# Final scaling of the first pair moved into the following units, and operand low parts divided anew between VectorE and GpSimd

## What was changed

Unit 7's final work of the first pair is no longer done there ahead of and at the evacuation. Unit 7 now only adds its part to `acc`, like any other unit. The scaling by `gb` and the addition of `x1` (loaded into `xb`) follow: tiles 0 and 1 on GpSimd and 2 and 3 on VectorE at the end of unit 7, tiles 4 and 5 on VectorE at the end of unit 8, tiles 6 and 7 at the end of unit 9. The second pair gets other memory for half of its accumulator (`acc2`). In unit 15 the pre-scaling on GpSimd stays; its first four reloads are issued ahead of the load of W2's parts, and the last four tiles' additions are all on VectorE.

Of the second pair's operands, the low parts of 0, 1 and 3 go from VectorE to GpSimd, that of 5 from GpSimd to VectorE, and VectorE makes those of 2 and 5 after its fourth evacuation. The four sums 3, 4, 2, 6 stand at other places. ScalarE makes the high part of 5 ahead of the hidden parts of batch 1, and that of 4 between the batches. Of the first pair's operands, the low parts of 0 and 1 stand behind the last attention products.

```diff
+        acc2 = put("acc2", [P, TT, D], F32, r_c + 2 * CB)
...
-        B_ORDER = ((0, 1, B12, 5, 3, 2, 4, 6), (0, 1, 3, 2, 4, 5, 6))
-        B_DVE = ((0, 1, B12, 5, 3, 2), (0, 1, 3, 2))
-        B_POOL = ((4, 6), (4, 5, 6))
+        B_ORDER = ((0, 1, B12, 5, 3, 2, 4, 6), (0, 1, 3, 2, 5, 4, 6))
+        B_DVE = ((0, 1, B12, 5, 3, 2), (2, 5))
+        B_POOL = ((4, 6), (0, 1, 3, 4, 6))
...
+        FIN_POOL = (0, 1)
+        FIN_DVE = ((2, 3), (4, 5), (6, 7))
... SyncE
+            def load_xb0(k):
+
+                if k < 2:
+                    sp.wait_ge(xt_full, 2 * TT)
+                elif k - 2 in FIN_POOL:
+                    sp.wait_ge(fin_pool, 2 * (k - 1))
+                else:
+                    sp.wait_ge(fin_dve, 2 * (k - 3))
+                b, t = 1 - k // TT, k % TT
+                sp.dma_start(xb[k % 2][:, :], x1_dram[b, t * P:(t + 1) * P, :]).then_inc(ld_xb[k % 2], 16)
...
+                if u == NG:
+                    for k in range(4, 6):
+                        load_xb0(k)
+                        store_out0(k - 2)
+                if u == UNITS - 1:
+                    for k in range(4):
+                        load_x1p(k)
                 if u > NG:
                     load_f2_parts(u)
...
+                if u == NG - 1:
+                    for k in range(2):
+                        load_xb0(k)
+                    for k in range(2, 4):
+                        load_xb0(k)
+                        store_out0(k - 2)
+                if u == NG + 1:
+                    for k in range(6, 8):
+                        load_xb0(k)
+                        store_out0(k - 2)
+                if u == NG + 2:
+                    for k in range(6, 8):
+                        store_out0(k)
                     load_gb(1)
-                if u % NG == NG - 1:
+                if u == UNITS - 1:
+                    for k in range(4, 2 * TT):
+                        load_x1p(k)
                     for k in range(2 * TT):
-                        load_x1p(u, k)
-                    for k in range(2 * TT):
-                        store_out(u, k)
+                        store_out1(k)
... ScalarE
-                if g == 0:
+                if g == KT - 1:
                     operand_hi(0, 1)
...
-                operands(2)
+                operands(2, 5)
                 hidden_hi(u, 1, 0)
                 hidden_hi(u, 1, 1)
+                operands(4)
                 hidden_hi(u, 0, 0)
                 hidden_hi(u, 0, 1)
                 prepare(5, 6)
-                operands(4, 5, 6)
+                operands(6)
... VectorE
-                if q == NG:
-                    dve.wait_ge(pre_done, 2 * TT)
...
-                    if t == 3 and b == NB - 1:
-                        operand_lo(0, 0)
...
-                if g == 2:
-                    operand_lo(0, 1)
             weight2_raw_lo(0)
+            operand_lo(0, 0)
+            operand_lo(0, 1)
...
-                    if u == NG:
-                        dve.wait_ge(fin_pool, TT)
-                        dve.wait_ge(fin_dve, TT)
...
+                def scale_and_add(k):
+                    i = k - 2
+                    dve.wait_ge(out_evac, 8 * (NG - 1) + k + 1)
+                    tile = acc_tile(0, k)
+                    nc.vector.tensor_tensor(tile, tile, gb_bc[:, 1 - k // TT, :], ALU.mult).then_inc(fin_dve, 1)
+                    dve.wait_ge(fin_dve, 2 * i + 1)
+                    dve.wait_ge(ld_xb[k % 2], 16 * (TT + k // 2 + 1))
+                    nc.vector.tensor_tensor(tile, tile, xb[k % 2][:, :], ALU.add).then_inc(fin_dve, 1)
...
-                        nc.vector.tensor_tensor(g1[k % 2][:, :], out_ps[t][:, :], gb_bc[:, j, :], ALU.mult).then_inc(out_evac, 1)
-                        if k % 2:
+                        if k in (2, 4):
+                            dve.wait_ge(fin_pool, 4 + k // 2)
+                        if k >= 3 and k != 4:
+                            dve.wait_ge(fin_dve, 12 + {3: 1, 5: 2, 6: 3, 7: 4}[k])
+                        nc.vector.tensor_tensor(g1[k % 2][:, :], out_ps[t][:, :], gb_bc[:, 1 - k // TT, :], ALU.mult).then_inc(out_evac, 1)
+                        if k % 2 or k >= TT:
                             add_final(k)
...
-                if u == NG - 1:
-                    operand_lo(1, 0)
-                    operand_sum(1, 3)
-                    operand_lo(1, 1)
                 u2_sum(0)
                 if tiles:
                     tile_mean()
                 u2_sum(1)
                 if u == NG - 1:
-                    operand_sum(1, 4)
+                    operand_sum(1, 3)
                 u4_sum(0)
                 u4_sum(1)
+                if u == NG - 1:
+                    operand_sum(1, 4)
...
                 if u == NG - 1:
-                    operand_lo(1, 3)
                     operand_sum(1, 2)
...
                 if u == NG - 1:
                     operand_sum(1, 6)
-                    operand_lo(1, 2)
...
                 for k in range(2 * TT):
                     evacuate(k)
+                    if u == NG - 1 and k == TT - 1:
+                        operand_lo(1, 2)
+                        operand_lo(1, 5)
+                if NG - 1 <= u <= NG + 1:
+                    for k in FIN_DVE[u - NG + 1]:
+                        scale_and_add(k)
... GpSimd
+                if u == NG - 1:
+                    for n in (0, 1, 3):
+                        operand_lo(1, n)
+                    hidden_lo()
+                    operand_lo(1, 4)
+                    operand_lo(1, 6)
+                    pool.wait_ge(ld_gb, 16)
+                    for k in FIN_POOL:
+                        tile = acc_tile(0, k)
+                        pool.wait_ge(out_evac, 8 * u + k + 1)
+                        nc.gpsimd.tensor_tensor(tile, tile, gb_bc[:, 1, :], ALU.mult).then_inc(fin_pool, 1)
+                        pool.wait_ge(fin_pool, 2 * k + 1)
+                        pool.wait_ge(ld_xb[k % 2], 16 * (TT + k // 2 + 1))
+                        nc.gpsimd.tensor_tensor(tile, tile, xb[k % 2][:, :], ALU.add).then_inc(fin_pool, 1)
```

More of the change, by code:

```diff
@@ L395, in build, with acc_tile @@
         assert [tr_at[("f2", 0, i)] % 2 for i in range(GB)] == [0, 1] and len(pj_at) % 2 == 0
+        def acc_tile(p, k):
+            if p == 0 or k < TT:
+                return acc[:, (1 - k // TT) * TT + k % TT, :]
+            return acc2[:, k % TT, :]
+        FIN_POOL = (0, 1)
+        FIN_DVE = ((2, 3), (4, 5), (6, 7))
         def prep_of(u):
@@ L545, in load_tile, with store_out0, load_x1p, store_out1 @@
                 sp.dma_start(xb[n % 2][:, :], x1_dram[b, t * P:(t + 1) * P, :]).then_inc(ld_xb[n % 2], 16)
-            def load_x1p(u, k):
-                n = 2 * TT * (u // NG) + k
+            def load_xb0(k):
[7 more added lines that the diff above has]
+                sp.dma_start(xb[k % 2][:, :], x1_dram[b, t * P:(t + 1) * P, :]).then_inc(ld_xb[k % 2], 16)
+            def store_out0(k):
+                if k in FIN_POOL:
+                    sp.wait_ge(fin_pool, 2 * (k + 1))
+                else:
+                    sp.wait_ge(fin_dve, 2 * (k - 1))
+                j, t = 1 - k // TT, k % TT
+                sp.dma_start(out[j, t * P:(t + 1) * P, :], acc_tile(0, k)).then_inc(st_out, 16)
+            def load_x1p(k):
                 if k >= 4:
-                    sp.wait_ge(pre_done, n - 3)
+                    sp.wait_ge(pre_done, k - 3)
                 else:
-                    sp.wait_ge(a_lo, a_all(prep_of(u)))
-                b, t = pair_batch(u, 1 - k // TT), k % TT
+                    sp.wait_ge(a_lo, a_all(prep_of(UNITS - 1)))
+                b, t = pair_batch(UNITS - 1, 1 - k // TT), k % TT
                 sp.dma_start(xp[k % 4][:, :], x1_dram[b, t * P:(t + 1) * P, :]).then_inc(ld_xp[k % 4], 16)
-            def store_out(u, k):
-                n = TT * (u // NG) + k // 2 + 1
-                if k % 2:
-                    sp.wait_ge(fin_dve, n)
+            def store_out1(k):
+                if k < TT and k % 2 == 0:
+                    sp.wait_ge(fin_pool, 4 + k // 2 + 1)
                 else:
-                    sp.wait_ge(fin_pool, n)
+                    sp.wait_ge(fin_dve, 12 + (k // 2 + 1 if k < TT else k - 1))
                 j, t = 1 - k // TT, k % TT
-                sp.dma_start(out[pair_batch(u, j), t * P:(t + 1) * P, :], acc[:, j * TT + t, :]).then_inc(st_out, 16)
+                sp.dma_start(out[2 + j, t * P:(t + 1) * P, :], acc_tile(1, k)).then_inc(st_out, 16)
             sp.dma_start(cs[:, :], c).then_inc(ld_c, 16)
@@ L1579, in operand_lo, with operand_done @@
                 nc.vector.tensor_tensor(bx_lo[x][:, :, :], b_source(p, n), bx_hi[x][:, :, :].bitcast(F32), ALU.subtract).then_inc(b_lo_dve, 1)
+            def operand_done(p, n):
+                if n in B_DVE[p]:
+                    dve.wait_ge(b_lo_dve, count(B_DVE, p, n))
+                else:
+                    dve.wait_ge(b_lo_pool, count(B_POOL, p, n))
```

(54 more changed lines are left out.)

## The computation

```python
mod = (_silu(c) @ wmod).reshape(4, 6, 1, -1)
sa, ca, ga, sb, cb, gb = (mod[:, i] for i in range(6))   # ga, gb kept at least 0.25 in size
h = _layernorm(x) * (1 + ca) + sa
x = x + ga * attention(h)          # 16 heads, elu+1 features, normalised, output projection
h = _layernorm(x) * (1 + cb) + sb
x = x + gb * ffn(h)                # fwht(silu(h @ W1.T) * (h @ W3.T)) @ W2.T
```

## Where the time went without the edit

| | |
|---|---|
| time, median of 3 runs | 821.93 us (821.34 to 822.23) |
| the profiled execution | 822.31 us, span 820.6 us, mean granted clock 0.981 |
| TensorE busy | 770.8 us (94%) |
| VectorE busy | 610.3 us (74%) |
| GpSimd busy | 466.1 us (57%) |
| ScalarE busy | 353.3 us (43%) |
| low TensorE clock (0.50) inside unit 7 and after | 549 to 551, 559 to 565 us |
| low clock in unit 15 | 808 to 814 us |
| spacing of matmuls in the same stream | 0.23 us at full clock, 0.43 us at 0.50 |

### Profiler output for the unedited kernel

The page is one execution under the profiler, slowest core; times in us unless marked ns, Lnnn a source line. Parts: engine busy times, 40 slices in busy tenths (PEclk is TensorE's granted clock), DMA queues, the critical chain, the costliest instruction groups (busy, mean ns, idle before and its releaser), DMA issues. The chain is left out here.

```text
span 820.6 us, 10308 instructions
## 1 busy us (share of the span) xinstructions
PE 770.8 (94%) x3429; PEld 611.9 (75%) x3429; DVE 610.3 (74%) x885; ACT 353.3 (43%) x592; POOL 466.1 (57%) x352
## 2 busy tenths in 40 slices
PE   6898999999998699999999999978999999999996
PEld 3674786786786487778888888856788888888884
DVE  5877574784787669989879778798757767766757
ACT  3646655656556345453543524332333333233220
POOL 4437427636636848727536545778663554455476
PEclk9998999999999899999999999998999999999998
DMA  8864313513652374334335224202342242241042
GB/s 243 156 171 143 122 53 105 165 52 98 195 105 65 111 193 93 92 113 80 105 75 127 74 58 102 91 14 106 74 96 72 39 100 72 34 102 52 0 154 103
DMA packets 201319, 82.17 MB, mean 100 GB/s; under 512 B 174764, under 2 KB 176816, under 8 KB 201272
## 3 DMA queue, kind: packets, MB, share of 16 engines
q1 hardware_dynamic: 184760, 77.40, 36.0%
q10 hardware_dynamic: 16512, 4.19, 2.3%
HBM read 61.61 MB, written 19.94 MB: 99 GB/s over the span
## 5 line engine op out<-in xcount | busy, mean ns | idle before, releaser
L671 PE MATMUL bank<-bx_hi,aw_hi 128*128 128x512 f32 x452 | 176.7, 391 | 4.3 <-DVE u L1811 3.2
L673 PE MATMUL bank<-bx_hi,aw_lo 128*128 128x512 f32 x452 | 176.5, 390 | 0.0
L672 PE MATMUL bank<-bx_lo,aw_hi 128*128 128x512 f32 x452 | 176.3, 390 | 0.0
L671 PE MATMUL bank<-f_hi,hd_hi 128*128 128x512 f32 x256 | 104.0, 406 | 11.2 <-DVE g L1878 6.6
L672 PE MATMUL bank<-f_lo,hd_hi 128*128 128x512 f32 x256 | 102.4, 400 | 0.0
L671 PEld LDWEIGHTS bank<-bx_hi,aw_hi 128*128 128x128 f32 x452 | 84.9, 188 | 23.4 <-issue 5.5
L673 PE MATMUL bank<-f_hi,hd_lo 128*128 128x512 f32 x256 | 102.1, 399 | 0.0
L2023 POOL TENSOR_TENSOR aw_lo<-ftr,aw_hi 128x512 fp32r<-128x512 f32 x74 | 100.5, 1372 | 0.1
L672 PEld LDWEIGHTS bank<-bx_lo,aw_hi 128*128 128x128 f32 x452 | 85.0, 188 | 18.1
L673 PEld LDWEIGHTS bank<-bx_hi,aw_lo 128*128 128x128 f32 x452 | 84.9, 188 | 18.0
L1811 DVE TENSOR_TENSOR u<-bank,u 128x512 f32<-128x512 f32 x120 | 80.3, 682 | 19.7 <-PE bank L673 19.7
(11 more groups left out here) (210 smaller groups left out, 1663.4 us busy)
## 6 DMA issues: line engine op xcount, KB each, us to landing
fraw<-in_L_ffn_W_dram SPq DMA_DIRECT2D x448, 32.0 KB, 1.9
wmx<-in_L_wmod_dram SPq DMA_DIRECT2D x4, 1024.0 KB, 6.2
c_raw<-in_L_ffn_W_dram SPq DMA_DIRECT2D x16, 256.0 KB
xt<-_attn_hidden_states_dram SPq DMA_DIRECT2D x16, 256.0 KB, 2.8
w_hadamard_scratch<-c_out ACTq DMA_DIRECT2D x8, 512.0 KB, 4.3
x_scratch<-xt SPq DMA_DIRECT2D x16, 256.0 KB, 2.1
f2raw<-w_hadamard_scratch SPq DMA_DIRECT2D x8, 512.0 KB, 3.6
xp<-x_scratch SPq DMA_DIRECT2D x16, 256.0 KB, 2.8
```

The lines of the kernel that those rows point to most:

```text
L671: nc.tensor.matmul(o, l_hi, r_hi, start=first, stop=False)
L672: nc.tensor.matmul(o, l_hi, r_lo, start=False, stop=False)
L673: return nc.tensor.matmul(o, l_lo, r_hi, start=False, stop=last)
```

## A guess before measuring

The prediction took TensorE to bound the kernel (770.8 of 820.6 us busy), so only its waits count. Gains of 2.2 + 3.8 + 2.7 = 8.7 us, a little off for units 8 and 9, gave 813.5 us, range 808.5 to 818.

## Timing with the edit

Run time went down by 1.1%.

The changed kernel takes 811.91 us (median of 4, 811.40 to 812.40) against 821.63 us for the kernel before on the same chip (median of 4, 820.93 to 822.23): ratio 0.9886, 95% interval 0.9872 to 0.9899, 9.7 us less. The profiled executions span 810.7 and 820.6 us.

A forecast was written before the change was run, and what follows sets the result against it.

The forecast's parts named there:

- the three places: Ahead of the last output projection 2.2 us, unit 7 with unit 8's start 3.8 us, the last unit 2.7 us.
- the three 2.2 us subtractions leaving VectorE's front: Unit 7: three low-part subtractions of 2.2 us each go from VectorE's front to GpSimd, counted towards the 3.8 us gain.
- both engines: Unit 7: the pre-scaling leaves VectorE and GpSimd; named beside the three subtractions, with no size of its own.
- the prediction's rival: End of unit 7: final operations, serialised by loads, engines slowing each other, hold VectorE 10 us longer; about 823 us; slower 0.05.
- the sum's 3.8 us: Unit 7 and unit 8's start: gain of 3.8 us, loss falling from about 14.8 to about 11 us.
- 11 us of loss left out of 14.8: Unit 7 loses about 14.8 us against a unit without waits (29.9 us); about 11 us stays after the change.
- 1.8 us for the sum that waits for a low part of GpSimd: Unit 7: the third sum now waits for GpSimd's third low part, estimated at 1.8 us of remaining loss.
- 2.7 us and 1.7 us of low clock ahead of the evacuations: Unit 7: the last sum still stands ahead of the evacuations, costing 2.7 us plus 1.7 us of low clock.
- 3.1 us and 1.7 us of clock at unit 8's first combine: Unit 8's start: eight final operations hold back first transposes and combine, some 3.1 us plus 1.7 us of clock.
- 2.2 us forecast: Before the last output projection: moving VectorE's 2.29 us subtraction behind the last attention product restarts TensorE about 2.2 us sooner.
- 2.7 us forecast: Last unit: early reload starts GpSimd's chain 5 to 6 us sooner; VectorE's additions cost about 1.4 us a tile; 2.7 us counted.
- a little off: Units 8 and 9: unsized deduction from the 8.7 us gain for the added final operations, giving 813.5 us.

## Review

### Why the prediction was right, and where its reasons were not

The forecast was 813.5 us, 8.4 us less than 821.9; measured were 811.9 us, 9.7 us less than the kernel before on the same chip. The size and the three places were right. The reason given for the largest of them was half wrong.

**The main cause of the measured outcome.** The time comes from three stretches: 3.0 us ahead of the last output projection of the attention, 4.7 us in units 7 and 8, 2.9 us in unit 15, less 1.0 us in unit 9. The main cause of the largest is the removal of GpSimd's sixteen pre-scaling operations from unit 7, where they ran beside VectorE's additions and subtractions on SBUF, the on-chip memory that holds the tiles. With these operations of the kernel before cut to one column and nothing else changed, its time fell by 6.9 us (ratio 0.9910), and the stretch from unit 7's first combine to unit 8's fifth evacuation from 69.7 to 64.5 us, a little less than the 65.1 us of the changed kernel. VectorE's six 128x1024 operations there fell from 12.3 to 7.3 us. The other way round, sixteen needless GpSimd operations put into unit 7 of a kernel without pre-scaling lengthened the same stretch by 3.0 us, again by as much as VectorE's operations on SBUF grew (3.05 us); by the median times that kernel was about 2.2 us slower, with intervals that overlap. The Trainium skill, page "SBUF — State Buffer", section "Who interferes with whom", states that a VectorE instruction with two SBUF inputs contends with a GpSimd instruction that reads SBUF, that one with at most one SBUF input, outside the 2-port modes, does not, and that issue order decides which of the two blocks. By that rule, the traces agree: operations with two SBUF inputs took 1.2 us alone and up to 2.35 us beside GpSimd, two combines with one input in PSUM (the memory of TensorE's banks) 1.28 us in both cases, and in unit 7 the 128x1024 operations that were lengthened are those that started behind GpSimd's.

The changed kernel did more than that in unit 7, and gave it back. Its first evacuation starts 21.7 us behind the first combine, against 24.5 us in the kernel before without pre-scaling and 29.9 us in the kernel before as it was; a wait of 5.6 us at the start of unit 8, told below, takes the difference back.

**The low parts moved to GpSimd: wrong.** The prediction counted the three 2.2 us subtractions leaving VectorE's front among the gains. With these three put back on VectorE in the changed kernel, it took 812.5 us against 811.9 us, and the stretch 65.2 us against 65.1 us. The step that failed took a duration measured under contention (2.2 us) as the operation's own: alone it is 1.2 us and fits between two combines. The removal of the pre-scaling was named, as leaving "both engines", but only as work taken away; that both engines slow each other on SBUF stood in the prediction's rival and not in its sum. That the sum's 3.8 us came near the 4.7 us measured is in part luck: it counted a gain that wasn't there and left out the one that was.

**What unit 7 and unit 8 still lose: right in sum, wrong in its terms.** The prediction had 11 us of loss left out of 14.8. The same stretch of units 13 and 14, in which TensorE waits for nothing, is 53.9 us in the kernel before; against it units 7 and 8 lose 15.8 us before, where the prediction had 14.8, and 11.1 us after. Its terms were: 1.8 us for the sum that waits for a low part of GpSimd (VectorE waited 0.75 us for it, TensorE then 0.7 us for the hidden low part); 2.7 us and 1.7 us of low clock ahead of the evacuations (TensorE waited 1.3 us, and the clock stayed at 1.00; the last sum took 1.2 us); 3.1 us and 1.7 us of clock at unit 8's first combine (a wait of 5.6 us, and a clock of 0.52 over 7 us, which I estimate at 2.8 us from 14 matmuls 0.20 us further apart each). So the prediction's errors went both ways and nearly cancelled. The last term was also its rival with the other sign, that VectorE would be held 10 us longer and the kernel take 823 us; it came true in kind and stayed within bounds. It came from two reloads that wait for GpSimd to free their memory (VectorE waited 2.37 and 1.90 us for them). With the two reloaded ahead of time into memory of their own, the wait was 3.8 us, the clock behind it stayed at 1.00, the stretch was 4.0 us shorter and the kernel took 809.5 us (ratio to the kernel before 0.9842 instead of 0.9886).

**The first stretch: right, 2.2 us forecast, 3.0 measured.** The two low parts behind the last attention product, alone in the kernel before, took it from 822.6 to 820.1 us (ratio 0.9969, 0.9954 to 0.9983) and brought unit 7's first combine 3.2 us forward, counted from a reciprocal ahead of the edit (263.34 instead of 266.59 us). TensorE's longest wait for a low part of these products fell from 3.0 to 1.2 us. The term counted one subtraction of 2.29 us; the trace has two in the way, and the other, at 270.35 us for 2.02 us, stood ahead of an earlier attention product. The edit moved both at once, so what each was worth was not measured.

**The last unit: right in size, 2.7 us forecast, 2.9 measured; in part another wait.** GpSimd's first addition waited 1.5 instead of 7.3 us for its reload, and its chain ended at 792.9 us, ahead of the hidden low part. With the reloads alone put behind W2's parts again, TensorE's 2.7 us wait came back, with a clock of 0.50 behind it, and the kernel took 815.1 us; the stretch from unit 15's first combine to the last addition was then 34.6 us, against 31.1 us with the early reloads and 34.0 us before. So the order of the reloads gives it all (3.5 us), and what is left, 0.6 us, I put down to the last additions on VectorE; the prediction's own price for those, about 1.4 us a tile, wasn't tried apart. The prediction had TensorE and VectorE wait for GpSimd's hidden low part at the end of the chain; for that TensorE waited only 0.7 us. Its 2.7 us were for VectorE's evacuations, and these came late because VectorE's last four operations on the hidden tiles ran beside GpSimd's chain: 5.6 us in the kernels with late reloads, 2.7 us with early ones. That is the cause of unit 7 once more.

**Units 8 and 9: not worked out.** The prediction took "a little off" for the final operations added there; it did not say how. They cost 1.0 us, in unit 9, in each of the five kernels traced that have them and in none of the three that haven't (31.1 to 31.2 us from one unit's fifth evacuation to the next one's, against 30.1 us). VectorE's transposes for the next weights stand behind the final operations and come later; GpSimd's weight work, which waits for them, then runs beside the product that makes the hidden tile, which takes 1.85 us instead of 0.69 us. These 1.16 us are the whole of it: up to the combine ahead of that product both kernels take 17.12 us from unit 8's fifth evacuation, and from there to unit 9's first evacuation 9.54 against 8.38 us; 0.98 us of it are left at the fifth. It was read from the traces and not tried by an edit.

What stays open: the needless GpSimd work brought back 3.0 us where taking the pre-scaling out of the kernel before won 5.2 us. In the first VectorE's 128x1024 operations started behind one of GpSimd's twice, in the second five times, and that fits the sizes; why the starts fell so differently was not tried. Nor was the move of one low part from ahead of the evacuations to behind the fourth of them tried by itself.

### What to carry to other kernels

A duration in the profile is one beside its neighbours: before costing an operation of VectorE that reads two tiles of SBUF, look for the same form while GpSimd is idle (here 1.2 against 2.1 to 2.35 us), and take the difference as a cost of GpSimd's work. Work that nobody waits for can still be on the path if it runs beside work that is; ask of every GpSimd chain what VectorE does meanwhile. And look at what a small reload waits for: issued ahead of the large transfers it was worth 3.5 us of the last unit here, and given memory of its own, so that it needn't wait for another engine to free it, 4 us of units 7 and 8.

### What was not expected of the hardware

- TensorE's clock: in a wait of 5.6 us with nothing to do, at the start of unit 8, it fell to its lower level (0.50, 1.2 GHz) at about 565.3 us, shortly before TensorE started again at 566.05 us, and rose at about 572.1 us (both from rows of half a microsecond). The same wait of 5.6 to 5.7 us was followed by 0.50 in all four kernels that have it. After a wait of 3.8 us at the same place, in the kernel with reloads in their own memory, it stayed at 1.00 (2.4 GHz). So 1.8 us less of waiting was worth 4.0 us. The length of one wait does not settle it: in unit 7 of the kernel before, waits of at most 2.9 us, one behind the other, were followed by 0.50 from 559 to 565 us.
- When VectorE and GpSimd meet on SBUF, either can be the one that is lengthened, and the start decides: in the kernel with needless GpSimd work, GpSimd's 128x512 addition took 2.25 us behind a subtraction of VectorE that had started 0.1 us earlier (1.21 us), and VectorE's next sum, started 1.2 us behind that addition, took 2.13 us.
